# Layer 2 attention: mask, negation and maximum of the scores in one VectorE instruction per head and tile

**Profile.** One profiled execution on the slowest core, in us unless ns is written; L12 is line 12 of the kernel. 1 busy time (PEld: TensorE's weight loads), 2 busy tenths in 40 slices (PEclk: granted clock), 3 DMA queues, 4 the chain that ended last, 5 costly groups with the idle time before them and its releaser, 6 DMA issues.

```text
span 1096.0 us, 16743 instructions
## 1 busy us (share of the span) xinstructions
PE 935.6 (85%) x5719; PEld 705.1 (64%) x5726; DVE 658.6 (60%) x2655; ACT 486.7 (44%) x1191; POOL 248.5 (23%) x279
## 2 busy tenths in 40 slices
PE   3465558999999979888998998889997999987998
PEld 1333336999666558845555554768886888864896
DVE  2999994322666653278585858687706566156434
ACT  2555544434465645556565757342432314322321
POOL 4454660333000011210001210613134011012111
PEclk9567778999999989999999999999998999976999
DMA  7100000223000037740000000001102000001793
GB/s 247 57 1 1 1 1 20 78 78 106 1 1 2 1 133 229 239 170 1 1 1 1 2 1 1 1 1 58 47 13 77 1 20 20 1 29 45 244 336 106
DMA packets 30339, 64.98 MB, mean 59 GB/s; under 512 B 2728, under 2 KB 18992, under 8 KB 29360
## 3 DMA queue, kind: packets, MB, share of 16 engines
q1 hardware_dynamic: 28208, 59.69, 16.0%
q0 software_dynamic: 1024, 2.10, 0.6%
q10 hardware_dynamic: 1024, 2.14, 0.5%
HBM read 58.15 MB, written 5.77 MB: 58 GB/s over the span
## 4 chain that ended last, share of the span: by engine, by line
PE 53%; DVE 27%; ACT 9%; issue 5%; DMA 3%; POOL 2%; SPq 0%; POOLq 0%; DVEq 0%; ACTq 0%
PE ps L891 16%; ACT a_probs L1619 6%; PE ps L951 5%; PE ps L2043 5%; DVE a_w L647 3%; DVE a_negmax L1670 3%; PE ps L1565 2%; PE ps L1470 2%; PE ps L1585 2%; PE ps L1206 2%; DVE a_top L644 2%; DVE a_top L651 2%; PE ps L1365 2%; PE ps L1487 2%; PE ps L1533 2%
## 5 line engine op out<-in xcount | busy, mean ns | idle before, releaser
L1619 ACT ACTIVATE a_probs<-ps,a_negmax 128x320 f32<-128x320 f32 x192 | 99.1, 523 | 74.5 <-DVE a_negmax L1670 72.3
L1670 DVE TENSOR_REDUCE a_negmax<-ps 128x2 f32<-128x640 f32 x96 | 77.6, 822 | 25.2 <-PE ps L1533 18.2
L1533 PE MATMUL ps<-a_k,a_q 64*128 64x320 f32 x384 | 72.5, 478 | 16.2 <-ACT a_probs L1619 16.1
L2055 ACT ACTIVATE f_h<-ps,vecs_sb 128x512 f32<-128x512 f32 x64 | 44.1, 689 | 88.1 <-PE ps L891 87.8
L1687 DVE TENSOR_SCALAR a_probs<-a_probs,a_sums 128x320 f32<-128x320 f32 x192 | 67.4, 393 | 3.4
L1550 PE MATMUL ps<-consts_sb,a_probs 128*128 128x128 f32 x384 | 58.5, 282 | 7.2 <-ACT a_probsT L1627 6.7
L1533 PEld LDWEIGHTS ps<-a_k,a_q 64*128 64x128 f32 x384 | 30.9, 187 | 49.7 <-ACT a_probs L1619 42.2
L2160 DVE SCALAR_TENSOR_TENSOR x_res<-ps,r_comb,x_res 128x128 f32<-128x128 f32 x64 | 18.0, 343 | 74.3 <-PE ps L2043 74.3
L1550 PEld LDWEIGHTS ps<-consts_sb,a_probs 128*128 128x128 f32 x384 | 43.7, 143 | 29.0 <-ACT a_probsT L1627 24.1
L201 POOL TENSOR_SCALAR r<-mv 128x4 f32<-128x4 f32 x16 | 3.2, 201 | 260.7 <-DVE mv L192 260.5
L1627 ACT ACTIVATE a_probsT<-ps 128x512 f32<-128x512 f32 x96 | 52.0, 601 | 20.7 <-PE ps L1552 20.6
(11 more groups left out here) (310 smaller groups left out, 2315.4 us busy)
## 6 DMA issues: line engine op xcount, KB each, us to landing
wf_sb<-wf_dram SPq DMA_DIRECT2D x24, 512.0 KB, 3.4
ws_sb<-wf_dram SPq DMA_DIRECT2D x16, 768.0 KB, 4.9
ws_sb<-wf_dram SPq DMA_DIRECT2D x22, 514.0 KB, 5.2
ws_sb<-ws_dram SPq DMA_DIRECT2D x4, 1024.0 KB, 6.2
wa_sb<-wf_dram SPq DMA_DIRECT2D x5, 768.0 KB, 4.9
routed_y<-wf_sb SPq DMA_DIRECT2D x8, 256.0 KB, 5.1
ws_sb<-ws_dram SPq DMA_DIRECT2D x4, 512.0 KB, 5.9
routed_x<-f_w_high SPq DMA_DIRECT2D x2, 704.0 KB, 11.6
```

Of the source, the lines that this page charges most:

```text
L1533: k.nc.tensor.matmul(k.ps[:, m, 0:self.KEYS], k.aq[64 * hh:64 * hh + 64, j, qt * P:(qt + 1) * P], self.keys(hh, j), start=True, stop=True) ...
L1619: k.nc.scalar.activation(k.ap[:, slot, :], k.ps[:, m, 0:self.KEYS], ACT.Exp, bias=k.anm[:, slot:slot + 1], scale=1.0, accum_out=k.asm[:, s ...
L1670: v.tensor_reduce(k.anm[:, slot:slot + 2], k.ps[:, banks, 0:self.KEYS], AX, ALU.max, negate=True).then_inc(self.s_mx, 2)
L2055: m = a(k.h[:, half, f, :], src, ACT.Gelu, bias=v("up_b", 4 * FC, e * FC + f), scale=1.0)
```

**Starting point.**

- median of 3 runs: 1101.77 us (1094.46 to 1101.96)
- profiled execution: 1098.15 us, its span 1096.0 us
- granted TensorE clock, mean of the span: 0.933
- busy, share of span: TensorE 85%, VectorE 60%, ScalarE 44%, GpSimd 23%
- attention of layer 2: about 470 to 690 us of the span

**Reference program.**

```python
def _L2_xattn_ref(x, latents, mask, g1, b1, g2, b2, Wq, Wkv, Wout):
    heads, dim_head = (16, 64)
    xn = layer_norm(x, g1, b1)
    ln_lat = layer_norm(latents, g2, b2)
    q = ln_lat @ Wq
    kv = jnp.concatenate([xn, ln_lat], axis=1) @ Wkv
    k, v = jnp.split(kv, 2, axis=-1)
    ...
    weight = jnp.einsum('bhld,bhnd->bhln', q * scale, k * scale)
    full_mask = jnp.concatenate([mask, jnp.ones((b, l), dtype=bool)], axis=1)
    weight = jnp.where(full_mask[:, None, None, :], weight, neg)
    weight = jax.nn.softmax(weight.astype(jnp.float32), axis=-1).astype(q.dtype)
    out = jnp.einsum('bhln,bhnd->bhld', weight, v)
    out = out.transpose(0, 2, 1, 3).reshape(b, l, heads * dim_head)
    return out @ Wout
...
x = x + _L2_xattn_ref(ctx_1024, _layernorm(x, axis=-1), mask_BxS2_bk0, ...)
```

**Modification.** The mask of a batch is spread to a row of 384 columns (mask, 256 zeros, mask), once per batch, from which each head takes the 320 that fit the order of its keys. One tensor_tensor_reduce per head and query tile then reads the scores from their bank, adds the mask, multiplies by -1, writes the masked and negated scores back to the bank, and keeps their minimum, which is the negated maximum. ScalarE's exponential multiplies by -1 in layer 2. Layer 1 keeps its reduction.

```diff
@@ act_exps
             k.nc.scalar.activation(k.ap[:, slot, :], k.ps[:, m, 0:self.KEYS], ACT.Exp, bias=k.anm[:, slot:slot + 1],
-                                   scale=1.0, accum_out=k.asm[:, slot:slot + 1]).then_inc(self.s_e, 1)
+                                   scale=1.0 if self.layer == 1 else -1.0, accum_out=k.asm[:, slot:slot + 1]).then_inc(self.s_e, 1)
@@
+    def dve_mask(self, dve, b):
+        k, v = self.k, self.k.nc.vector
+        mask = k.maskf[:, b * N:(b + 1) * N]
+        wait(dve, self.s_mx, 4 * (self.G0 + self.NP * b))
+        if b == 0:
+            v.memset(k.am[:, N:self.KEYS], 0.0)
+        v.tensor_copy(k.am[:, 0:N], mask)
+        v.tensor_copy(k.am[:, self.KEYS:], mask).then_inc(self.s_mk, 1)
+        dve.wait_ge(self.s_mk, b + 1)
+
     def dve_maxes(self, dve, b, j):
         k, v, g = self.k, self.k.nc.vector, self.G0 + self.NP * b + j
+        if self.layer == 2 and j == 0:
+            self.dve_mask(dve, b)
         for qt in range(TB):
             banks = slice(2 * qt, 2 * qt + 2)
             dve.wait_ge(self.s_s, 4 * g + 2 * qt + 2)
-            if self.layer == 2:
-                sc = k.ps[:, banks, :].rearrange("p m n -> p (m n)")[:, S:S + 512].rearrange("p (m n) -> p m n", m=2)[:, :, 0:N]
-                v.tensor_tensor(sc, sc, k.maskf[:, b * N:(b + 1) * N].unsqueeze(1).to_broadcast([P, 2, N]), ALU.add).then_inc(self.s_mk, 1)
-                dve.wait_ge(self.s_mk, 2 * (g - self.G0) + qt + 1)
             slot = 4 * (j % 2) + 2 * qt
-            v.tensor_reduce(k.anm[:, slot:slot + 2], k.ps[:, banks, 0:self.KEYS], AX, ALU.max, negate=True).then_inc(self.s_mx, 2)
+            if self.layer == 1:
+                v.tensor_reduce(k.anm[:, slot:slot + 2], k.ps[:, banks, 0:self.KEYS], AX, ALU.max, negate=True).then_inc(self.s_mx, 2)
+                continue
+            for hh in range(2):
+                sc = k.ps[:, 2 * qt + hh, 0:self.KEYS]
+                mask = k.am[:, 0:self.KEYS] if hh else k.am[:, N:]
+                v.tensor_tensor_reduce(sc, sc, mask, -1.0, -NEG, ALU.add, ALU.min,
+                                       k.anm[:, slot + hh:slot + hh + 1]).then_inc(self.s_mx, 1)
@@ allocate
         k.asm = s3("a_sums", [P, 8])
+        k.am = s3("a_mask", [P, S + 2 * N])
```

**Predicted.** The prediction took a VectorE and ScalarE loop of 4.34 us a step as the bound, then TensorE at about 4.1 us. Gains of 6.5, 2.5 and perhaps 2 us made about 11 us: 1091 us expected, between 1082 and 1104.

**Outcome.** The edit saved 1.1% of the run time.

The changed kernel took 1086.49 us (median of 4 runs, 1083.63 to 1090.25), beside 1098.12 us for the kernel before: ratio 0.9887, 95% interval 0.9855 to 0.9919. It is faster by 1.1%. The profiled execution took 1086.9 us, with a span of 1085.1 us.

A forecast was written before the change was run, and what follows sets the result against it.

The forecast's parts named there:

- the sum: Whole kernel: 6.5 us from 28 steps, 2.5 us from first scores, perhaps 2 us from steps with extra work; about 11 us.
- The price of the new instruction: On VectorE in layer 2: about 0.49 us busy, perhaps 0.41 us from start to start; a pair 0.82 to 0.98 us.
- The loop was to become 3.7 us long: VectorE and ScalarE loop in a layer 2 step: loses about 0.7 us by the earlier first exponential, from 4.34 us.
- TensorE would stop the gain: Layer 2 step: TensorE works at most 4.16 us, probably 4.1, so a step goes from 4.34 to about 4.1 us.
- The count of steps: Layer 2 attention: 28 steps going from 4.34 to about 4.1 us give 6.5 us.
- the extra work of the first and last batch: Layer 2 steps carrying norm and router work on VectorE in those batches: perhaps 2 us more gain.
- The first scores that stand alone in the chain: Start of each batch in layer 2: 4 times 0.6 us, or 2.5 us gain.
- The way to a slower kernel: New instruction above 0.57 us start to start makes VectorE's work grow; at 0.7 us, about 1115 us; slower by over 1% 0.10.

**Why the prediction was right: two limits fell together, and the stage gained more than the sum said.**

A range of 1082 to 1104 us around 1091 us was forecast; 1086.49 us was measured, with an interval of 0.8 to 1.5% around the gain of 1.1%. The direction and the range held, though "faster by over 1%" had been given a slightly smaller chance (0.43) than "within 1%" (0.47). Two terms of the sum were too small. That the sum of 11 us came so near to the 11.6 us between the two medians is luck in part: the attention stage of layer 2 won 16.0 us, and the first trace lost 4.7 us again behind it. Of the 4.5 us between 1091 and 1086.49 us most is the starting point: the forecast went from 1101.77 us, and the kernel before has 1098.12 us in the comparison.

**Main cause.** A step is the work on one pair of heads, a clean step one without other work on VectorE. In a clean step the kernel before went round a loop of 4.34 us: mask and maximum on VectorE, four exponentials on ScalarE, the last scaling on VectorE, the next mask. VectorE's own work was 4.17 us, hardly less. (This is the step of a run with the same 1.13 us for a pair, in which VectorE alone sets the pace.) The change lowers both. Its two instructions for a query tile, a pair, take 0.90 us instead of 1.13, and the first exponential starts after one instruction of 0.45 us, not after the pair. The stage is the time from the first key matmuls of layer 2 to the start of its last output projection. What the runs showed:

| kernel | a pair on VectorE | first signal | clean step | stage |
|---|---|---|---|---|
| before | 1.13 us | after the pair | 4.34 us | 218.04 us |
| earlier signal alone (mask add as before, a reduction and a signal for each head) | 1.13 us | per head | 4.17 us | 212.59 us |
| shorter work alone (the change, but both signals after the second instruction) | 0.90 us | after the pair | 4.07 us | 210.29 us |
| no mask at all (one reduction of both heads) | 0.74 us | after the reduction | 3.89, then 3.97 us | 206.02 us |
| the change | 0.90 us | per head | 3.67, then 3.97 us | 202.00 us |

Neither part alone gives the gain: the shorter work gives 7.75 us, the earlier signal alone 5.45 us, both 16.04 us. Both together bring more than the parts' 13.20 us since each alone leaves a limit standing: with the earlier signal alone VectorE's work of 4.17 us, with the shorter work alone the loop of 4.07 us.

**Step by step.**

- That the chain of waits was a loop through VectorE and ScalarE of 4.34 us, with VectorE nearly full, was right.
- The price of the new instruction was forecast at 0.49 us busy and 0.41 us from start to start. It was 0.521 us busy and 0.45 us from start to start: a pass of 0.39 us and 0.06 us of an accumulator read in the chain. A pair of 0.90 us lies inside the forecast of 0.82 to 0.98 us. The Trainium skill, Vector Engine (DVE) Microarchitecture Reference, section 5.2, gives 1.0417 ns a column and about 75 ns an instruction for built-in operations, which makes an estimate of 0.41 us for 320 columns. The measured 0.45 us lies 0.04 us above it; this instruction also has the accumulator read.
- The loop was to become 3.7 us long by losing 0.7 us. 4.34 - 0.7 is 3.64, so 3.6 and not 3.7. The measured 3.67 us in batch 0 is close to it by luck, since it is VectorE's own work, not the path through ScalarE: the chain of waits there holds only VectorE. The path itself can be estimated at 3.62 us: it is 4.07 us when the first signal comes one instruction of 0.45 us later.
- That TensorE would stop the gain was right; its bound was mis-sized. I took at most 4.16 us from its busy time before, and 4.1 us as likely. It is 3.97 us: the busy time before held stretched matmuls. The eight score matmuls of a step, for one, stand with 1.49 us in the trace of before and with 1.35 us in that of the change:

```profile
549.18 1.49 PE L1533 MATMUL ps<-a_k,a_q 64*128 64x320 f32 x8
```

```profile
548.10 1.35 PE L1533 MATMUL ps<-a_k,a_q 64*128 64x320 f32 x8
```

- The count of steps was too high. A batch has 6 intervals between the starts of its steps 1 to 7, so 24 in all and not 28. With 0.37 us for each (4.34 to 3.97) that would be 8.9 us, where the forecast had 6.5.
- The bound does not hold in every step. In steps that carry other work, and in the first clean steps of a batch, TensorE has time in hand, and there the whole 0.67 us a step is won (4.34 to 3.67 us). From the exponentials of step 1 to those of step 7, batch 0 went from 28.85 to 24.87 us and batch 3 from 28.71 to 24.65 us, 4.0 and 4.1 us each, where batch 1 won 2.8 us and batch 2 3.4 us. Together that is 14.3 us. Against it stood 6.5 us for an even gain and 2 us for the extra work of the first and last batch. So TensorE's bound and the steps with extra work are the two terms that were too small.
- The first scores that stand alone in the chain were given 0.6 us a batch. From the output projection of batch 0 in the chain to the first exponential of step 1 of batch 1 it was 538.92 - 527.71 = 11.21 us and is 534.31 - 523.77 = 10.54 us: 0.67 us. The start of batch 0 won 1.0 us, so the four make 3.0 us. The ends of the first two batches, from step 7 to the output projection, took 0.6 and 0.9 us longer than before, and those of the other two 0.2 and 0.1 us less; the sum had no term for them. 14.3 + 3.0 - 1.2 is the stage's gain of 16.0 us but for rounding.
- The stage won 16.0 us, where the sum said 11. In the first trace of the change 4.7 us were lost again behind the attention, from the last output projection to the end (413.2 us against 408.5), mostly in stretches with a lower granted clock: 10.33 us at 0.83 where the kernel before had 8.84 us at 1.00, and 10.90 us at 0.84 where it had 9.20 us at 1.00. A second trace of the same kernel lost 1.0 us there. The medians of the two series were 11.6 and 16.0 us under the kernel before of the same series.
- The way to a slower kernel, over 0.57 us from start to start for the new instruction, did not come: it was 0.45 us.

The Trainium skill, Perfetto Trace Analysis, section Optimizing Scalar/DVE Operations, says that where ScalarE and VectorE aren't saturated but cause bubbles on other engines, "breaking up instructions may allow work to be completed sooner". The runs agree, as far as VectorE had idle time left: with the reduction split in two and nothing else changed a clean step fell from 4.34 to 4.17 us, and the kernel by 0.5% (ratio 0.995, 0.9923 to 0.9976). 0.17 us is all that lay between the loop and VectorE's own work in such a step.

What stays open: why the granted clock was lower just behind the attention in some traces than in others of nearly the same work (0.95 to 0.98 over the same stretch), and why a cast there took 1.56 us in one trace of the change and 0.43 us in the other. No run here tells.

**What to carry to other kernels.**

Where an engine is nearly full and also stands in a loop with another, compute both: its work a step, and the length of the loop. The earlier signal alone stopped at VectorE's work (4.17 us here), the shorter work alone at the loop (4.07 us); both together went on to 3.67 us, and to the third engine's 3.97 us where no other work gave that engine time. A signal for each head is worth as much as the work saved: the kernel with no mask at all but one signal for two heads had a longer attention stage, 206.0 against 202.0 us.

Don't take a waiting engine's busy time as its bound: TensorE was busy 4.16 us a step while it waited for others, and needed 3.97 us once it set the pace.

**What the runs showed of the hardware.**

- A reduction of 640 PSUM columns took 0.74 us from start to start, two of 320 in its place 0.81 us. Behind the mask add they cost VectorE no time all the same: a pair took 1.13 us either way, since the mask add took 0.32 to 0.33 us from start to start against 0.39 to 0.40.
- A tensor_tensor_reduce over 320 columns, with scores read from and written back to PSUM, mask in SBUF and accumulator out, runs at 0.45 us from start to start. Its accumulator read is 0.14 us long and overlaps the next instruction; 0.06 us of it counts.
- The same kernel, twice traced, had 99.63 and 96.16 us for the same stretch, at a mean granted clock of 0.95 and 0.96.
